# Expert MLP beside the sort: two PSUM banks, half transposes in the gate bank, a time table of the stages, three expert weight buffers

## The edit

- The halves of a slot take turns in two banks, `mlp0_ps` and `mlp1_ps`. There is no `turn_ps` any more: each expert is transposed by itself into the last quarter of `gate_ps` and copied out by itself (twice as many copies on ACT, each of 128 columns instead of 256).
- PE's order in a slot is up half 0, transpose 0, up half 1, down of the slot before, transpose 1, gate of the next tile. In the last tile's own MLP the transpose of slot k now stands ahead of the down of slot k-1.
- The places of silus, copies, products and gate copies are taken from a table of when each of the 72 group stages would begin, by a formula over their sizes; slots are evenly spaced in that time, from stage 8 to the sort's end.
- Expert weights have three buffers (WB = 3) instead of two.

```diff
-NG, NE, EPAIRS = 2, E0 // 2, E0 // 2
+NG, NE, EPAIRS, WB = 2, E0 // 2, E0 // 2, 3
...
-            FIRST, EVERY = 8, 3
             SLOTS = EPAIRS + 1
-            assert NST >= FIRST + EVERY * SLOTS
-
-            closing = [mlp_ps, gate_ps, swap[0][:, 0:512], swap[1][:, 0:512]]
+            begins, end = [], 0.0
+            for _, _, length, _, blocks, alive in STAGES:
+                for _ in range(NG):
+                    begins.append(end)
+                    end += 0.35 + 2.12e-3 * NE * length * (blocks + alive)
+            FIRST = begins[16]
+            EVERY = (end - FIRST - 1.0) / SLOTS
+
+            def place(k, later):
+
+                return next((x for x, begin in enumerate(begins) if begin >= FIRST + k * EVERY + later), len(begins) - 1)
+
+            AT = {(what, k): place(k, later) for k in range(SLOTS) for what, later in
+                  (("silu0", 2.0), ("unturn0", 2.5), ("product0", 4.0), ("silu1", 6.5), ("product1", 8.0),
+                   ("unturn1", 9.0), ("gates", 13.0))}
+
+            closing = [mlp0_ps, mlp1_ps, swap[0][:, 0:512], swap[1][:, 0:512]]
+            turn_ps = gate_ps[:, 3 * P:4 * P]
+
+            def turn_count(t, k, c):
+
+                return 2 * t * EPAIRS + (2 * k + c if t < FULL else k)
...
-                            if n >= 2:
-                                before = divmod(n - 2, EPAIRS)
+                            if n >= WB:
+                                before = divmod(n - WB, EPAIRS)
                                 sp.wait_ge(downed, mlp_count(before[0], before[1] + 1) + 1)
-                            sp.dma_start(expert_w[n % 2][:, :, :], dram["expert_w"][2 * k:2 * k + 2, :, :].rearrange(
-                                "e p n -> p e n")).then_inc(weights_in[n % 2], 16)
+                            sp.dma_start(expert_w[n % WB][:, :, :], dram["expert_w"][2 * k:2 * k + 2, :, :].rearrange(
+                                "e p n -> p e n")).then_inc(weights_in[n % WB], 16)
...
                         if free > 0:
                             pe.wait_ge(keys, free)
+                        if t >= 2:
+                            pe.wait_ge(unturned, turn_count(t - 2, k, 1) + 1)
...
-                    def turn(t, k):
-
-                        if k:
-                            pe.wait_ge(unturned, t * EPAIRS + k)
-                        elif t:
-                            pe.wait_ge(updated, 2 * t)
+                    def turn(t, k, c):
+
+                        if turn_count(t, k, c):
+                            pe.wait_ge(unturned, turn_count(t, k, c))
+                        pe.wait_ge(keys, min(RT, t + 2) * EPAIRS + (k if t + 2 < RT else 0))
                         pe.wait_ge(weighed, t * EPAIRS + k + 1)
-                        for c, slot in enumerate([2 * k, 2 * k + 1] if t < FULL else [k]):
-                            last = nc.tensor.transpose(turn_ps[0:K0, c * P:(c + 1) * P], picked[:, slot, :], ident[:, :])
-                        last.then_inc(turned, 1)
+                        slot = 2 * k + c if t < FULL else k
+                        nc.tensor.transpose(turn_ps[0:K0, 0:P], picked[:, slot, :], ident[:, :]).then_inc(turned, 1)
...
+                        if k == 0 and h and t:
+                            pe.wait_ge(updated, 2 * t)
                         if k and h == 0:
                             w = t * EPAIRS + k - 1
-                            pe.wait_ge(weights_in[w % 2], 16 * (w // 2 + 1))
-                            pe.wait_ge(unturned, w + 1)
+                            pe.wait_ge(weights_in[w % WB], 16 * (w // WB + 1))
+                        if k:
+                            pe.wait_ge(unturned, turn_count(t, k - 1, h if t < FULL else 0) + 1)
...
+                            if t:
+                                up(t - 1, k, 0, [mlp0_ps, mlp1_ps])
+                                if k < EPAIRS:
+                                    turn(t - 1, k, 0)
+                                up(t - 1, k, 1, [mlp0_ps, mlp1_ps])
+                                if k:
+                                    down(t - 1, k - 1)
+                                if k < EPAIRS:
+                                    turn(t - 1, k, 1)
                             if t < LAST and k < EPAIRS:
                                 gate(t + 1, k, gate_ps, (t + 1) * EPAIRS + k)
-                            if t:
-                                if k:
-                                    turn(t - 1, k - 1)
-                                    down(t - 1, k - 1)
-                                up(t - 1, k, 0, [mlp_ps])
-                                up(t - 1, k, 1, [mlp_ps])
...
+                    turn(LAST, 0, 0)
                     up(LAST, 0, 0, closing)
                     up(LAST, 0, 1, closing)
-                    for k in range(SLOTS):
+                    for k in range(1, SLOTS):
+                        up(LAST, k, 0, closing)
+                        up(LAST, k, 1, closing)
                         if k < EPAIRS:
-                            turn(LAST, k)
-                            up(LAST, k + 1, 0, closing)
-                            up(LAST, k + 1, 1, closing)
-                        down(LAST, k)
+                            turn(LAST, k, 0)
+                        down(LAST, k - 1)
+                    down(LAST, EPAIRS)
...
-                    def unturn(t, k):
-                        act.wait_ge(turned, t * EPAIRS + k + 1)
-                        n = 2 * width(t)
-                        nc.scalar.activation(picked_t[:, k % 2, 0:n], turn_ps[0:K0, 0:n], ACT.Copy).then_inc(unturned, 1)
+                    def unturn(t, k, c):
+                        act.wait_ge(turned, turn_count(t, k, c) + 1)
+                        nc.scalar.activation(picked_t[:, k % 2, c * P:(c + 1) * P], turn_ps[0:K0, 0:P],
+                                             ACT.Copy).then_inc(unturned, 1)
...
-                        k, part = hook(s)
-                        if k is not None and g == 1:
-                            if part == 0 and k and t:
-                                unturn(t - 1, k - 1)
-                            if part in (1, 2) and t:
-                                gate_silu(t - 1, k, part - 1, [mlp_ps])
-                            if part == 1 and k < EPAIRS and t < LAST:
+                        x = NG * s + g
+                        for k in range(SLOTS):
+                            if t and x == AT["silu0", k]:
+                                gate_silu(t - 1, k, 0, [mlp0_ps, mlp1_ps])
+                            if t and k < EPAIRS and x == AT["unturn0", k]:
+                                unturn(t - 1, k, 0)
+                            if t and x == AT["silu1", k]:
+                                gate_silu(t - 1, k, 1, [mlp0_ps, mlp1_ps])
+                            if t and k < EPAIRS and x == AT["unturn1", k]:
+                                unturn(t - 1, k, 1)
+                            if t < LAST and k < EPAIRS and x == AT["gates", k]:
                                 take_gates(t + 1, k, gate_ps)
...
+                                for k in range(SLOTS):
+                                    if t and NG * s + g == AT["product0", k]:
+                                        multiply(t - 1, k, 0, [mlp0_ps, mlp1_ps])
+                                    if t and NG * s + g == AT["product1", k]:
+                                        multiply(t - 1, k, 1, [mlp0_ps, mlp1_ps])
...
-                            k, part = hook(s)
-                            if part in (1, 2) and t:
-                                multiply(t - 1, k, part - 1, [mlp_ps])
```

More of the change, by code:

```diff
@@ L790, in moe_phase @@
         product = [sb(f"moe_product{u}", [H2, 4 * P]) for u in range(2)]
-        expert_w = [sb(f"moe_expert_w{u}", [H2, 2, 4 * D]) for u in range(2)]
+        expert_w = [sb(f"moe_expert_w{u}", [H2, 2, 4 * D]) for u in range(WB)]
         summed = sb("moe_summed", [H2, 2 * P])
         squares = sb("moe_squares", [H2, 2 * P])
-        deviation = sb("moe_deviation", [H2, P])
         tail_inverse = sb("moe_tail_inverse", [H2, P])
@@ L802, in moe_phase @@
         with ExitStack() as inner:
-            gate_ps, turn_ps, mlp_ps, total_ps = [inner.enter_context(nc.psum_tensor(f"moe_{n}_ps", [P, 512], F32))
-                                                  for n in ("gate", "turn", "mlp", "total")]
+            gate_ps, mlp0_ps, mlp1_ps, total_ps = [inner.enter_context(nc.psum_tensor(f"moe_{n}_ps", [P, 512], F32))
+                                                  for n in ("gate", "mlp0", "mlp1", "total")]
             swap = [inner.enter_context(nc.psum_tensor(f"moe_swap{g}", [P, 1024], F32)) for g in range(NG)]
@@ L811, in moe_phase @@
                 "inverted used weighed turned unturned upped silued multiplied downed")
-            (weights_in0, weights_in1, total_taken, centred, squared, varied, rooted, tail_inverted, tail_scaled, mixed1,
```

(46 more changed lines are left out.)

## The computation

```python
y = _moe_mlp(hidden_states, sg_w, su_w, sd_w)
for i in range(E):                                   # E = 16
    gate_feature = hidden_states * pe[i] @ gate_w + gate_b
    gate_weight, gate_idx = jax.lax.top_k(gate_feature, K)      # K = 96 of 192
    gate_weight = jax.nn.softmax(gate_weight, axis=-1)
    gathered = jnp.take_along_axis(hidden_states, gate_idx, axis=-1)
    y = y + _moe_mlp(gathered * gate_weight, eg_w[i], eu_w[i], ed_w[i])
# _moe_mlp(x, gw, uw, dw): silu(x @ gw) * (x @ uw) @ dw
# then a norm of y, and a two-layer mix: silu(yn @ m1_w + m1_b) @ m2_w + m2_b
```

## The kernel as it stood

| | before |
|---|---|
| median of 3 runs | 2717.63 us |
| the profiled execution | 2718.47 us |
| its span | 2716.8 us |
| PE busy | 1504.4 us (55%) |
| DVE busy | 1987.7 us (73%) |
| ACT busy | 1564.4 us (58%) |
| POOL busy | 957.6 us (35%) |
| predicated copies of the sort on DVE | 833.5 us + 798.5 us, 648 each |
| issue of a pair's weights to landing, median | 4.3 us |
| granted TensorE clock, mean | 0.625 of full speed |

### Its profile

How to read it: one execution, slowest core, us unless ns; L and a number is a source line. 1 busy time by engine, 2 the same in 40 slices (tenths; PEclk the granted TensorE clock), 3 DMA queues, 4 the chain that set the end, 5 groups by cost and what they waited for, 6 DMA issues and landing times. The chain is left out here.

```text
span 2716.8 us, 25152 instructions
## 1 busy us (share of the span) xinstructions
PE 1504.4 (55%) x7802; PEld 1212.2 (45%) x7802; DVE 1987.7 (73%) x2215; ACT 1564.4 (58%) x2749; POOL 957.6 (35%) x825
## 2 busy tenths in 40 slices
PE   6898010345344445344344354354675899659994
PEld 4665000234233334334333343343665677458883
DVE  4673999999999999999999999998930277401111
ACT  1232676876877877877867867877741333123331
POOL 2100445544545544544544544544420000031112
PEclk7756555565566665665665665665655755679997
DMA  3002300011011011011011011010111000056662
GB/s 93 1 0 69 99 0 0 0 35 35 0 35 35 5 30 35 9 27 35 9 27 35 9 31 31 9 35 27 35 44 44 0 0 0 33 197 261 237 246 92
DMA packets 51117, 132.38 MB, mean 49 GB/s; under 512 B 8743, under 2 KB 31117, under 8 KB 46670
## 3 DMA queue, kind: packets, MB, share of 16 engines
q1 hardware_dynamic: 33918, 59.06, 7.9%
q0 software_dynamic: 8192, 68.12, 6.6%
q10 hardware_dynamic: 8912, 4.09, 0.6%
HBM read 115.18 MB, written 16.07 MB: 48 GB/s over the span
## 5 line engine op out<-in xcount | busy, mean ns | idle before, releaser
L915 POOL TENSOR_TENSOR moe_less_by<-moe_pairs 128x512 f32<-128x512 f32 (+11 forms) x648 | 823.5, 1271 | 1057.5 <-DVE moe_pairs L1282 860.4
L1279 DVE COPY_PREDICATED moe_pairs<-moe_swap,moe_pairs 128x1024 f32<-128x1024 int32 (+11 forms) x648 | 833.5, 1286 | 74.0 <-ACT moe_swap L1209 72.7
L1282 DVE COPY_PREDICATED moe_pairs<-moe_swap,moe_held 128x1024 f32<-128x1024 int32 (+13 forms) x648 | 798.5, 1232 | 22.3
L1207 ACT ACTIVATE moe_held<-moe_pairs 128x1024 f32<-128x1024 f32 (+13 forms) x648 | 658.5, 1016 | 238.2 <-DVE moe_pairs L1282 235.7
L1209 ACT ACTIVATE moe_swap<-moe_less_by 128x512 f32<-128x512 f32 (+11 forms) x648 | 385.8, 595 | 151.8 <-POOL moe_less_by L915 148.6
L966 PE MATMUL moe_mlp_ps<-moe_picked_t,moe_expert_w 96*96 96x128 f32 (+1 forms) x1056 | 232.3, 393 | 391.0 <-DVE moe_product L1238 375.4
L966 PEld LDWEIGHTS moe_mlp_ps<-moe_picked_t,moe_expert_w 96*96 96x96 f32 x1056 | 201.9, 254 | 412.8 <-DVE moe_product L1238 394.0
L930 PE MATMUL moe_gate_ps<-early_gate_e,normed 97*128 97x384 f32 (+1 forms) x272 | 178.3, 807 | 186.8 <-ACT moe_pairs L1073 110.6
L983 PE MATMUL moe_total_ps<-moe_product,moe_expert_w 96*96 96x128 f32 (+1 forms) x1152 | 225.3, 379 | 93.5 <-DVE moe_product L1238 93.5
L983 PEld LDWEIGHTS moe_total_ps<-moe_product,moe_expert_w 96*96 96x96 f32 x1152 | 206.6, 248 | 112.6 <-DVE moe_product L1238 112.5
L930 PEld LDWEIGHTS moe_gate_ps<-early_gate_e,normed 97*128 97x128 f32 (+1 forms) x272 | 80.1, 324 | 236.4 <-ACT moe_pairs L1073 120.1
(11 more groups left out here) (235 smaller groups left out, 2066.4 us busy)
## 6 DMA issues: line engine op xcount, KB each, us to landing
ex_w<-in_ex_w POOLq DMA_DIRECT2D x34, 1764.5 KB, 10.0
moe_expert_w<-in_expert_w SPq DMA_DIRECT2D x72, 576.0 KB, 4.3
x_slots<-zeros SPq DMA_DIRECT2D x1, 4992.0 KB, 17.3
y_slots<-zeros SPq DMA_DIRECT2D x1, 4992.0 KB, 33.3
ex_x<-x_slots POOLq DMA_DIRECT2D x34, 96.0 KB, 7.5
y_slots<-ex_y ACTq DMA_DIRECT2D x34, 96.0 KB, 1.7
patches<-in_patches SPq DMA_DIRECT2D x2, 864.0 KB, 8.6
out<-ex_h_rows SPq DMA_DIRECT2D x2, 384.0 KB, 3.0
```

The lines of the kernel that those rows point to most:

```text
L915: nc.gpsimd.tensor_tensor(by, high[:, 0], low[:, 0], ALU.subtract).then_inc(compared, 1)
L1207: nc.scalar.activation(dst, low[:, :, 0:alive], ACT.Copy).then_inc(marked, 1)
L1279: nc.vector.copy_predicated(low, spread(flags.unsqueeze(1), [P, 2, blocks, span]), high).then_inc(lowered, 1)
L1282: nc.vector.copy_predicated(high[:, :, 0:alive], spread(flags[:, 0:alive].unsqueeze(1), [P, 2, alive, span]), aside).then_inc(swapped, 1)
```

## On the chip

The edit saved 1.6% of the run time.

The kernel after took 2676.33 us (median of 4 runs, 2675.84 to 2677.85) beside 2718.36 us for the kernel before (2715.86 to 2724.12): a ratio of 0.9843, 95% interval 0.9826 to 0.9860. It is faster by 42.0 us, or 1.6%, and the interval leaves out 1. The span of the profiled execution fell from 2716.8 to 2674.2 us, by 42.6 us.

What follows compares the result with a forecast made beforehand. It took DVE to pace the sort and PE's waits for weights to bound the last tile's MLP. Gains of 10, 23.5 and 1.5 us sum to 35 us: 2717.6 - 35 = 2682.6 us, 8 in 10 between 2668 and 2695.

Steps and rivals of the forecast that it cites:

- The size of that term: Last tile's own MLP: third buffer loads a slot earlier, earlier transpose hides its copy; 5.9 us a slot, 23.5 us gained.
- That DVE sets the pace in the sort: Sort: DVE is busy 210.86 of 220 us in a tile's stretch, so only the other 9 us can shrink.
- The term of the sort: Sort, all tiles: 10 us gained out of DVE's 59 us of waits for flags and silus.
- That two banks and the time table take most of ACT's wait away: Sort: both together should remove most of ACT's 48.8 us of waits for PE's up matmuls.
- all of ACT's wait for ups down to the single bank: Sort: ACT waits 48.8 us because the second half waits for the first half's product in one bank.
- The estimate of 1.5 us for a shorter wait where the sort ends: End of the sort: a shorter wait of the second-last tile's tail, estimated at 1.5 us.
- The way to a slower kernel: Sort: second up waits for tail's update, gate copies hit short stages; 40 us lost, about 2734 us; chance of slower 0.02.

## Looking back

### Why the prediction was right, and which terms were mis-sized

The prediction was 2682 us, between 2668 and 2695, and the kernel took 2676.33 us, 42.0 us less than before. Below, an up is the first layer's matmuls of an MLP slot, which fill a PSUM bank, a down those of its second layer, and a slot one pair of experts, the first slot the shared MLP. The flags that ACT makes tell DVE which pairs to swap, so DVE can't swap before them.

**The main cause is the third weight buffer in the last tile's own MLP.** Before, a load of a pair's weights could be issued only when the down of two slots back had freed its buffer, just ahead of the up that needs it, and took 4.1 to 4.6 us to land, with PE idle for 4.0 to 4.5 us in six of seven periods (from one slot's up to the next). The prediction read this from the timeline and said that the load would be issued a slot earlier and PE's own work would stay. With the third buffer alone added to the kernel before, seven periods went from 64.8 to 42.1 us and the kernel to 2697.3 us; with it alone taken out of the changed kernel they went from 37.2 back to 64.9 us. So it gave 22.6 of the 42.6 us by which the span fell. The Trainium skill, DMA: Bandwidth & Descriptors, section Rules for kernel authors, advises to issue the DMA early and wait for its semaphore late; the two runs agree with it, as PE waited for no load once the load was issued a slot earlier.

**The size of that term was off.** For the buffer and the earlier transpose together the prediction gave 23.5 us, with a period of 5.9 us; it came to 27.5 us, with 5.3 us. It added the full lengths of PE's rows, 2.8 us of up, 2.8 us of down and 0.3 us for the transpose, but these rows overlap: from start to start the up took 2.6 us, the transpose 0.2 us and the down 2.5 us. ACT's copy of the transpose cost nothing, as predicted. With the transpose put back behind the down alone, the period was 6.02 us and the kernel took 5.3 us more.

**That DVE sets the pace in the sort, and that the change can only take from its waits, was right.** DVE's work was 1987.7 and then 1989.1 us, and the seven full tiles with an MLP beside them went from 201.1 to 199.6 us on average.

**The term of the sort was mis-sized: 10 us of DVE's 59 us of waits were to go, and the sort fell by 17 us.** The prediction took the sort as one stretch and worked its 10 us out from no row. The full tiles gave 10.6 us. The last tile, whose stages are half as long while the MLP beside it is that of a full tile, gave another 6.4 us. All of DVE's 5.9 us of waits for silus had lain there, and they are gone; with them DVE's waits in that tile fell from 12.1 to 6.1 us.

**That two banks and the time table take most of ACT's wait away was right of the banks and wrong of the table.** With silus, products and copies at fixed places, every third stage, instead of the table the kernel took 2676.37 us, the same. With one bank at those fixed places the sort was 13.5 us longer, and ACT waited 34.6 us for expert ups instead of 6.8 us. One bank means that PE may not write the second half until DVE has read the first half's product, so an up, a silu and a product stand in line in three engines that also serve the sort. The Trainium skill, PSUM — Partial Sum Buffer, section Summary: rules for kernel authors, says to target a different bank for reading while a matmul runs. A kernel with one bank keeps the two apart by waiting, and the price of that wait depended on the places, 13.5 us at fixed ones and 195 us (sum over the tiles) with the table.

This is such a wait in the kernel before, in one of its full tiles:

```profile
1161.42 0.40 DVE L1238 TENSOR_TENSOR moe_product<-moe_silu,moe_mlp_ps 96x256 f32<-96x256 f32 x1
...
1161.87 2.02 PE L966 MATMUL moe_mlp_ps<-moe_picked_t,moe_expert_w 96*96 96x128 f32 x8 [9.76 <-DVE moe_product L1238]
...
1163.93 0.38 ACT L1131 ACTIVATE moe_silu<-moe_mlp_ps 96x256 f32<-96x256 f32 x1 [1.18 <-PE moe_mlp_ps L966]
...
1165.16 0.59 ACT L1209 ACTIVATE moe_swap<-moe_less_by 128x512 f32<-128x512 f32 x1
...
1165.78 1.30 DVE L1279 COPY_PREDICATED moe_pairs<-moe_swap,moe_pairs 128x1024 f32<-128x1024 int32 x1 [0.88 <-ACT moe_swap L1209]
```

The first half's product lets PE start the second up, ACT waits 1.18 us for it, the flags come late and DVE idles 0.88 us. With one bank at the fixed places, and PE's new order, DVE idles 0.87 us at this point of a tile; with two banks at the same places only 0.34 us:

```profile
1162.23 1.30 DVE L1307 COPY_PREDICATED moe_pairs<-moe_swap,moe_pairs 128x1024 f32<-128x1024 int32 x1 [0.34 <-ACT moe_swap L1237]
```

**The prediction put all of ACT's wait for ups down to the single bank, and that was too much.** Of the 48.8 us before, counted by half from ACT's timeline, 26.5 us stood ahead of a second half's silu and 22.4 us ahead of a first half's. With PE's new order and the half transposes the waits ahead of first halves were 6.9 us with one bank and 6.8 us with two, and the third buffer alone left them at 22.4 us. So they went with the order and the half transposes, not with the bank. This is one of them in the kernel before:

```profile
1040.17 3.73 PE L983 MATMUL moe_total_ps<-moe_product,moe_expert_w 96*96 96x128 f32 x16 [0.72 <-DVE moe_product L1238]
...
1043.69 1.92 PE L966 MATMUL moe_mlp_ps<-moe_picked_t,moe_expert_w 96*96 96x128 f32 x8
...
1045.64 0.38 ACT L1131 ACTIVATE moe_silu<-moe_mlp_ps 96x256 f32<-96x256 f32 x1 [1.77 <-PE moe_mlp_ps L966]
1045.92 0.86 ACT L1073 ACTIVATE moe_pairs<-moe_gate_ps 128x384 f32<-128x384 f32 x1
...
1047.72 0.99 DVE L1279 COPY_PREDICATED moe_pairs<-moe_swap,moe_pairs 128x768 f32<-128x768 int32 x1 [1.25 <-ACT moe_swap L1209]
```

PE does the gates, the transposes and the down of the slot before ahead of the first up. ACT waits 1.77 us for that up, then copies gates for 0.86 us, and the flags for the next group come 1.25 us late. Such a gap, 1.25 to 1.64 us, stood at this place in five of the seven full tiles before and in none after. The new order, in which the first up stands ahead of that down, with the half transposes shortened it, not the bank: at the fixed places, in one such tile each, DVE idled there 0.85 us with one bank and 0.81 us with two. What the second bank took away is ACT's wait ahead of second halves, 27.7 us with one bank and none with two. In DVE's time the second bank is worth 13.5 us, and the order, the half transposes and the third buffer together 3.7 us.

**The estimate of 1.5 us for a shorter wait where the sort ends was too high: it was 0.7 us.** The second-last tile's tail has the same chain in both.

**The way to a slower kernel did not come.** The prediction feared that the first slot's second up, which now waits for the tail's update on DVE, would hold up ACT in each tile and cost 40 us. PE does wait there, 28.0 us in 7 tiles. ACT waited 8.6 us, in six tiles, for the silus that follow, at most 1.4 us at a time, and DVE idled there no longer than before, as ACT runs a group ahead. Only in the last tile did a wait reach DVE: ACT waited 1.30 us for the first up of its first slot, and DVE then idled 1.35 us where it had not before.

**Not foreseen:** 0.6 us more ahead of the sort and 2.1 us more behind the MLP, in parts that the change doesn't touch. Their cause stays open. Over all eight kernels these two stretches lay between 269.8 and 274.1 us and between 633.6 and 639.2 us, so both differences are smaller than that spread.

The sum: 27.5 + 17.0 + 0.1 (the first tile) + 0.7 - 0.6 - 2.1 = 42.6 us, where the prediction had 23.5 + 10 + 1.5 = 35 us. All three terms had the right sign, two of them were too small, and the third too large. Part of the nearness is luck: the terms together fell 10 us short, and the 2.7 us lost in untouched parts hid some of that.

### What to carry to other kernels

- Count buffers by time, not by the habit of two: what matters is the time from the freeing of a buffer to the landing of its next load (here 4.1 to 4.6 us) against the work that stands between that moment and the use. In the full tiles, with slots some 17 us apart, two were enough: with two buffers in the changed kernel they took 1397.6 us against 1397.1 us. In the last MLP two left nothing between the down that frees a buffer and the up that needs it, and three left a whole slot, 5.3 us. That one buffer gave 22.6 of the 42.6 us.
- Look at the stretches where nothing overlaps first. The last MLP held 2.4% of the span (64.8 of 2716.8 us) and gave 65% of the gain (27.5 of 42.6 us), while the sort with 63% of the span gave 40% of it.
- A hand-placed schedule and the number of banks belong together: test each alone. The table without the second bank cost 193 us against both together; the second bank without the table gave all that both gave.
- When an engine waits for another, ask which instruction it waits for. Two waits of ACT for ups looked alike in the list, and one kind went with the second bank, the other with PE's new order and the half transposes.

### What the runs showed of the hardware

In the last MLP after, PE is busy without a gap and its granted clock still stays at 0.50, which is 1.2 GHz, as before. This is the window of that stretch before (length, busy us of PE, its weight loads, DVE, ACT and POOL, granted clock, DMA share, GB/s):

```profile
2018.28:2083.05 64.77, 38.97 (x231) 36.92 (x232) 3.96 (x14) 5.72 (x21) 0.00 (x0) 0.50 0.21 55
```

And after:

```profile
2001.09:2038.32 37.23, 37.19 (x231) 37.04 (x232) 3.98 (x15) 5.32 (x21) 0.00 (x0) 0.50 0.31 80
```

PE was busy 37.19 of 37.23 us, and each of these matmuls kept its 0.37 us. Of the 27.5 us gained, 25.8 us is idle time that is gone (64.77 - 38.97), and 1.8 us is less busy time for the same 231 matmuls, whose rows overlap more. No part of it is a faster clock. Later in the same execution, from 2400 to 2670 us, the granted clock was 0.94 with PE busy 222.26 of 270 us. So in this stretch a PE that was busy throughout did not go with a high clock; why it did not stays open.
